# A two-layer graph kernel: rows spread by DMA, a recut turn, and x in four buffers

**Profiler page.** One profiled execution on the slowest core, in us unless ns is written; L12 is line 12 of the kernel. 1 busy time (PEld: TensorE's weight loads), 2 busy tenths in 40 slices (PEclk: granted clock), 3 DMA queues, 4 the chain that ended last, 5 costly groups with the idle time before them and its releaser, 6 DMA issues.

```text
span 1126.0 us, 21132 instructions
## 1 busy us (share of the span) xinstructions
PE 1113.2 (99%) x7440; PEld 1009.8 (90%) x7440; DVE 897.1 (80%) x2732; ACT 610.3 (54%) x1182; POOL 79.5 (7%) x107
## 2 busy tenths in 40 slices
PE   8999999999999999999999999999999999999997
PEld 5899999989999989999989999989999989999986
DVE  4777888777888777888777888777888777889765
ACT  4655556555555555555555555555555555555641
POOL 0000000000000000000000000000000000000000
PEclk9999999999999999999999999999999999999999
DMA  5001000111000110000110100111100111100001
GB/s 205 20 20 38 24 25 28 37 37 37 28 24 23 37 37 37 33 23 19 37 37 37 37 19 19 37 37 37 37 19 19 37 37 37 37 19 20 20 20 38
DMA packets 20771, 38.54 MB, mean 34 GB/s; under 512 B 1808, under 2 KB 2320, under 8 KB 20752
## 3 DMA queue, kind: packets, MB, share of 16 engines
q1 hardware_dynamic: 20752, 38.28, 9.7%
HBM read 21.50 MB, written 16.78 MB: 34 GB/s over the span
## 4 chain that ended last, share of the span: by engine, by line
PE 97%; DVE 1%; ACT 1%; DMA 1%; issue 0%; SPq 0%; POOL 0%; DVEq 0%; POOLq 0%
PE bank L290 23%; PE bank L288 23%; PE bank L289 23%; PE bank L331 5%; PE bank L333 5%; PE bank L332 5%; PE bank L295 3%; PE bank L380 2%; PE bank L341 2%; PE bank L351 2%; PE bank L407 1%; DMA xt<-in_x 1%; PE bank L425 0%; SPq L240 0%; DVE pw L824 0%
## 5 line engine op out<-in xcount | busy, mean ns | idle before, releaser
L577 ACT ACTIVATE yt<-bank,rinv_col 128x256 f32<-128x256 f32 x128 | 56.9, 473 | 186.0 <-DVE rinv_col L833 186.0
L331 PE MATMUL bank<-gt_hi,pw_hi 128*128 128x258 f32 x512 | 145.3, 284 | 0.7 <-DVE pw_lo L762 0.5
L333 PE MATMUL bank<-gt_hi,pw_lo 128*128 128x258 f32 x512 | 144.8, 283 | 0.0
L332 PE MATMUL bank<-gt_lo,pw_hi 128*128 128x258 f32 x512 | 144.5, 282 | 0.0
L721 POOL TENSOR_TENSOR rstd<-var_eps,minus_half 128x2 f32<-128x2 f32 x64 | 55.3, 865 | 939.0 <-DVE var_eps L775 939.0
L288 PE MATMUL bank<-m_hi,h2t_hi 128*128 128x512 f32 x256 | 103.9, 406 | 0.0
L839 DVE TENSOR_TENSOR x<-xt,yn 128x512 f32<-128x512 f32 x64 | 41.4, 688 | 78.1 <-ACT yn L583 78.1
L288 PE MATMUL bank<-t_hi,h2t_hi 128*128 128x512 f32 x256 | 102.6, 401 | 0.0
L290 PE MATMUL bank<-m_hi,h2t_lo 128*128 128x512 f32 x256 | 101.6, 397 | 0.0
L289 PE MATMUL bank<-m_lo,h2t_hi 128*128 128x512 f32 x256 | 101.2, 395 | 0.0
L290 PE MATMUL bank<-t_hi,h2t_lo 128*128 128x512 f32 x256 | 100.8, 394 | 0.0
(11 more groups left out here) (158 smaller groups left out, 3130.3 us busy)
## 6 DMA issues: line engine op xcount, KB each, us to landing
xt<-in_x SPq DMA_DIRECT2D x32, 512.0 KB, 3.4
out_x<-result SPq DMA_DIRECT2D x31, 512.0 KB, 2.8
stage_a<-in_wl SPq DMA_DIRECT2D x4, 256.0 KB, 3.5
stage_b<-in_wg SPq DMA_DIRECT2D x1, 1024.0 KB, 8.2
x<-in_wv SPq DMA_DIRECT2D x1, 512.0 KB, 7.7
result<-in_wv SPq DMA_DIRECT2D x1, 512.0 KB, 8.4
out_x<-result SPq DMA_DIRECT2D x2, 256.0 KB, 2.0
wcat<-in_adj_wq_wk SPq DMA_DIRECT2D x1, 258.0 KB, 6.3
```

What stands on the lines that cost most here:

```text
L331: nc.tensor.matmul(dst, pw_hi[:, j, ms], gt_hi[:, j, :], start=(j == 0), stop=False)
L332: nc.tensor.matmul(dst, pw_hi[:, j, ms], gt_lo[:, j, :], start=False, stop=False)
L333: last = nc.tensor.matmul(dst, pw_lo[:, j, ms], gt_hi[:, j, :], start=False, stop=(j == FT - 1))
L577: nc.scalar.activation(yt[:, m, :], bank[YT_BANK[m]][:, 0:C], ACT.Copy, scale=rinv_col[:, m:m + 1]).then_inc(s.yt_scaled, 1)
```

**Old kernel.**

- time, median of 3 runs: 1127.22 us (1125.67 to 1127.39)
- span of the profiled execution: 1126.0 us
- TensorE matmuls busy: 1113.2 us (99%), 7440 instructions
- VectorE busy: 897.1 us (80%)
- ScalarE busy: 610.3 us (54%)
- GpSimd busy: 79.5 us (7%)
- chain that ended last: TensorE 97%, VectorE 1%, ScalarE 1%, DMA 1%

**Reference program.**

```python
h = relu(layernorm(x))
# layer 0: attention over the 512 columns with scores leaky_relu(q + k)
q = einsum('c,bcn->bn', wq, h);  k = einsum('c,bcn->bn', wk, h)
scores = q[:, None, :] + k[:, :, None]
att = softmax(where(scores > 0, scores, 0.01 * scores), axis=-1)
agg = einsum('bcn,bmn->bcm', h, att)
x = x + relu(einsum('oc,bcm->bom', adj, agg) + bm[None, :, None])
h = relu(layernorm(x))
# layer 1: two kernels over the 256 rows, mixed by a gate
z_l = h @ W_lang.T;  z_g = h @ W_grav.T;  v = h @ W_V.T
A_l = maximum(zn @ zn.T, 0) * not_eye            # zn: rows of z_l over their norms
A_g = exp(-maximum(sq + sq.T - 2 * z_g @ z_g.T, 0) / (2 * sigma**2)) * not_eye
K = w_l * row_stochastic(A_l * adj) + (1 - w_l) * row_stochastic(A_g * adj)
x = x + (K @ v) @ W_O.T
```

**Patch.** Rows are spread by DMA: each partition writes its few numbers in one contiguous piece to a scratch tensor in memory, and the tensor is read back to all partitions. k and q's partition maximum go together (5 numbers a partition), the two norms go together (4 numbers). The exponential of the row is now taken on the whole row of 512 on every partition rather than on the column. The norms are sorted to row order by a ScalarE copy, and the shift of q moves to GpSimd. The turn is cut elsewhere: the adj product of batch a stands in the turn before (`adj_h(a, ...)` instead of `adj_h(c, ...)`), K's transposes and the mix of batch e come after the Gram halves, and both value products end the turn. x has four buffers in place of two plus two for the residual sum, which is added in place; the loop runs over four turns.

```diff
+            def write_k(c):
+                sp.wait_ge(s.q_top_done, c.n + 1)
+                sp.dma_start(k_scratch[:, :], qk[:, FT:2 * FT + 1]).then_inc(s.k_out, 16)
+            def read_k(c):
+                sp.wait_ge(s.k_out, 16 * (c.n + 1))
+                sp.dma_start(k_rows[:, :, :].rearrange("q p s -> q (p s)"),
+                             k_scratch.rearrange("p s -> (p s)").partition_broadcast(P)).then_inc(s.k_in, 16)
+            def write_norms(e):
+                sp.wait_ge(s.norms_done, (RT + 1) * (e.n + 1))
+                sp.dma_start(norm_scratch[:, :], norms[:, :, :].rearrange("p s r -> p (s r)")).then_inc(s.norm_out, 16)
+            def read_norms(e):
+                sp.wait_ge(s.norm_out, 16 * (e.n + 1))
+                sp.dma_start(norm_rows, norm_scratch.rearrange("p s -> (p s)").partition_broadcast(P)).then_inc(s.norm_in, 16)
...
+            def turn(b, norm0, load, finish):          # SyncE
+                a, e = after(b, 2), after(b, -1)
+                if norm0:
+                    write_k(a)
+                write_norms(b)
+                if norm0:
+                    read_k(a)
+                read_norms(b)
+                if finish:
+                    store(e)
+                    if load:
+                        load_x(after(e, 4))
...
-            def row_of(dst, col):
-                return nc.tensor.matmul(dst, col.broadcast_to((P, P)), ident[:, :], is_transpose=True,
-                                        start=True, stop=True)
...
+            def turn(b, norm0, finish):                # TensorE
+                a, c, e = after(b, 2), after(b, 1), after(b, -1)
                 pe.wait_ge(s.h2t_hi_done, 2 * (b.n + 1))
                 pe.wait_ge(s.h2t_lo_done, 2 * (b.n + 1))
-                values(b, 0)
-                max_q(c)
+                project(b, ul_hi, ul_lo, s.tl_done, TL_BANK, (0, 1))
+                project(b, ul_hi, ul_lo, s.tl_done, TL_BANK, (2, 3))
+                pe.wait_ge(s.gt_lo_done, FT * (c.n + 1))
+                if finish:
                     pe.wait_ge(s.v_lo_done, RT * b.n)
-                    mix(e, 0, OUT_BANK)
-                    mix(e, 1, OUT_BANK)
+                project(b, ug_hi, ug_lo, s.tg_done, TG_BANK, (0, 1))
+                project(b, ug_hi, ug_lo, s.tg_done, TG_BANK, (2, 3))
                 pe.wait_ge(s.tl_lo_done, 2 * (b.n + 1))
                 weighted(c, (0, 1))
                 weighted(c, (2,))
                 weighted(c, (3,))
+                pe.wait_ge(s.tg_lo_done, 2 * (b.n + 1))
+                half_gram(b, 0)
+                transpose_y(c)
+                half_gram(b, 1)
+                if norm0:
+                    adj_h(a, (0, 1))
+                if finish:
+                    pe.wait_ge(s.relu_done, RT * (c.n + 1))
+                    transpose_k(e)
+                turn_over(b)
+                if norm0:
+                    adj_h(a, (2, 3))
+                if finish:
+                    pe.wait_ge(s.kt_lo_done, b.n)
+                    mix(e, 0)
+                    mix(e, 1)
+                if norm0:
+                    pe.wait_ge(s.gt_lo_done, FT * a.n + 2)
+                transpose_h2(c)
+                if norm0:
+                    pe.wait_ge(s.gt_lo_done, FT * (a.n + 1))
+                values(b, 0)
                 if finish:
                     pe.wait_ge(s.added, RT * b.n)
-                half_gram(0, 0, FT // 2)
-                transpose_y(c)
-                half_gram(0, FT // 2, FT)
-                half_gram(1)
-                values(b, 1, 0, 1)
-                turn_over(b)
-                values(b, 1, 1, FT)
-                transpose_h2(c)
-                rows_norms(b)
+                values(b, 1)
...
+            def exp_row(c):                            # ScalarE
+                act.wait_ge(s.t_row_done, c.n + 1)
+                nc.scalar.activation(r_row[:, :], r_row[:, :], ACT.Exp, bias=neg_shift[:, 0:1],
+                                     scale=1 - SLOPE).then_inc(s.r_row_done, 1)
+            def sort_norms(b):
+                act.wait_ge(s.norm_in, 16 * (b.n + 1))
+                nc.scalar.copy(norm_row.rearrange("q s (r p) -> q (s r) p", p=P),
+                               norm_rows.rearrange("q (p k) -> q k p", p=P)).then_inc(s.norms_sorted, 1)
...
             def max_of_q(c):                           # VectorE
-                dve.wait_ge(s.q_row_done, c.n + 1)
-                nc.vector.reduce_max(q_max[:, :], bank[ROW_BANK][:, 0:P], AX_X).then_inc(s.q_max_done, 1)
+                dve.wait_ge(s.k_in, 16 * (c.n + 1))
+                nc.vector.reduce_max(q_max[:, :], k_rows[:, :, FT], AX_X).then_inc(s.q_max_done, 1)
+            def clamp_row(c):
                 dve.wait_ge(s.q_max_done, c.n + 1)
+                nc.vector.tensor_scalar(r_row[:, :].rearrange("q (j p) -> q p j", p=P), k_rows[:, :, 0:FT],
+                                        q_max[:, 0:1], T_MAX, ALU.add, ALU.min).then_inc(s.t_row_done, 1)
...
-                    nc.vector.tensor_tensor(x1[c.p][:, r, :], xt[c.p][:, r, :], yn[:, r, :],
+                    nc.vector.tensor_tensor(xt[c.x][:, r, :], xt[c.x][:, r, :], yn[:, r, :],
                                             ALU.add).then_inc(s.x1_done, 1)
...
+            def turn(b, norm0, finish):                # VectorE
+                c, a, e = after(b, 1), after(b, 2), after(b, -1)
                 max_of_q(c)
+                clamp_row(c)
+                if finish:
+                    low_v(e, 1)
+                low_tl(b, 0)
+                weights_p(c, 0, FT)
+                low_tl(b, 1)
                 low_p(c, 0, FT)
...
```

More of the change, by code:

```diff
@@ L30 @@
 from concourse import mybir
-Batch = namedtuple("Batch", "n p half")
+Batch = namedtuple("Batch", "n p x round")
 def after(b, k):
-    return Batch(b.n + k, (b.p + k) % 2, b.half + (b.p + k) // 2)
+    return Batch(b.n + k, (b.p + k) % 2, (b.x + k) % 4, b.round + (b.x + k) // 4)
 def graph_layers_kernel(nc, x, adj, adj_wq_wk, bm, wl, wg, wv, wo_t, gate_logit, log_sigma, out):
@@ L91, in graph_layers_kernel @@
         gate_inv = sb("gate_inv", [P, 2])
-        xt = [sb(f"xt{p}", [P, RT, N]) for p in range(2)]
-        x1 = [sb(f"x1_{p}", [P, RT, N]) for p in range(2)]
+        xt = [sb(f"xt{k}", [P, RT, N]) for k in range(4)]
         stats = sb("stats", [P, 2, RT, 6])
@@ L122, in graph_layers_kernel @@
         h2 = sb("h2", [P, RT, N])
-        h2t_hi = sb("h2t_hi", [P, FT, C], f32r)
-        h2t_lo = sb("h2t_lo", [P, FT, C], f32r)
+        h2t_hi = [sb(f"h2t_hi{p}", [P, FT, C], f32r) for p in range(2)]
+        h2t_lo = [sb(f"h2t_lo{p}", [P, FT, C], f32r) for p in range(2)]
         t_hi = sb("t_hi", [P, FT, 2, C], f32r)
         t_lo = sb("t_lo", [P, FT, 2, C], f32r)
-        v_hi = [sb(f"v_hi{i}", [P, N], f32r) for i in range(3)]
-        v_lo = [sb(f"v_lo{i}", [P, N], f32r) for i in range(3)]
+        v_hi = [sb(f"v_hi{i}", [P, N], f32r) for i in range(RT)]
+        v_lo = [sb(f"v_lo{i}", [P, N], f32r) for i in range(RT)]
         diag = sb("diag", [P, 4, P])
-        sq = sb("sq", [P, 2, RT])
+        sq_l = sb("sq_l", [P, RT])
+        norms = sb("norms", [P, 2, RT])
         sq_guard = sb("sq_guard", [P, RT])
-        rnorm = sb("rnorm", [P, RT])
-        al = sb("al", [P, RT, C])
+        rnorm, sq_g = norms[:, 0, :], norms[:, 1, :]
         dist = sb("dist", [P, RT, C])
@@ L152, in graph_layers_kernel @@
         YT_BANK = [2, 3, 4, 7]
-        Y_BANK = H2T_BANK = TL_BANK = [2, 3]
+        Y_BANK = TL_BANK = [2, 3]
+        H2T_BANK = [4, 7]
         V_BANK = TG_BANK = [0, 1]
         S_BANK = [5, 6]
-        ROW_BANK, KT_BANK = 7, 4
-        OUT_BANK, LAST_OUT_BANK = S_BANK, [2, 3]
+        KT_BANK = 2
+        OUT_BANK = [3, 2]
+        k_scratch = nc.dram_tensor("k_scratch", [P, FT + 1], f32)
+        norm_scratch = nc.dram_tensor("norm_scratch", [P, 2 * RT], f32)
         def two_tiles(t, i):
@@ L172, in graph_layers_kernel @@
         s_rows, gram = stage_a[:, 0:RT, :], stage_a[:, RT:2 * RT, :]
[L176 to L180 removed]
+        kg, norm_row, al = (stage_b[:, t, :].rearrange("p (r c) -> p r c", c=C) for t in range(3))
+        norm_rows, kmat = stage_b[:, 3, :], kl
+        wv_stage = [xt[3], result]
+        wo_stage = [t[:, :, :].rearrange("p r c -> p (r c)") for t in (dist, kl)] + [yn[:, r, :] for r in range(RT)]
         wv_hi, wv_lo = ([both_kinds(t, d) for d in range(FT)] for t in (t_hi, t_lo))
[L184 to L188 removed]
+        wo_hi, wo_lo = ([t[:, :] for t in v] + [two_tiles(h2t[1], i) for i in range(2)]
+                        for v, h2t in ((v_hi, h2t_hi), (v_lo, h2t_lo)))
+        names = """weights_in adj_in small_in wl_in0 wl_in1 wl_in2 wl_in3 wg_in wvo_in x_in0 x_in1 x_in2 x_in3 stored
             ident_zero ident_done consts_done adj_off_done wcat_split gate_exp_done gate_den_done
@@ L222, in f @@
             return t.bitcast(f32)
+        FIRST = batch(0)
         @block.sync
@@ L252, in _ @@
```

(220 more changed lines are left out.)

214 lines of the change are left out of this document (83 added, 131 removed).

**After the run.** Slower: a run takes 1.2% more time than it did.

The changed kernel takes 1140.54 us (median of 4 runs, 1135.27 to 1142.49) against 1127.22 us before: the ratio is 1.0115, with an interval of 1.009 to 1.014. It is slower by 1.2%, where 1099 us had been forecast.

A forecast was written before the change was run, and what follows sets the result against it. TensorE was taken to bound the kernel from the second turn to the next to last. From 1127.2 us, 32.5 saved over the turns and 4 added for both ends gave 1099 us, range 1090 to 1112.

The forecast's parts named there:

- TensorE bounds the kernel, and each turn sheds 1.05 us: Second turn to next to last: TensorE busy 34.00 of 34 us; removing its work saves 1.05 us a turn.
- The nine transposes and one restart: TensorE's stream, each batch: nine 128x128 row transposes removed save about 1.0 us, one restart fewer saves 0.08 us.
- The rest of the recut only reorders the products: Within each turn: beyond the removed transposes and restart, the recut only changes the products' order; no cost was charged.
- the condition that nothing new makes TensorE wait: TensorE's stream: the saving counts in full provided the change brings no new wait there; no size was given.
- the expected 32 us: Over 31 turns: savings of 1.05 us a turn come to about 32 us.
- The row's round trip is hidden in a turn: Within a turn: about 5.5 us through memory hides behind some 15 us of products, though VectorE's order is tight.
- The strongest way to a slower kernel: Every turn: row's read queues behind norms' write, VectorE's weights come 1.5 us late; 46 us more, 1145 us; slower 0.09.
- 4 us for both ends: First batch's row and last batch's norms: their round trips through memory aren't hidden, charged 4 us together.

**Why the prediction was wrong.**

The main cause: the change makes the loop body four turns long instead of two. At each loop end TensorE then stands still while its instructions are read in again, and VectorE stands still too, in part because its row lands late there. With the changed kernel's loops cut back to two turns, rows by DMA and recut turn kept, the time fell from 1140.54 to 1115.95 us, 24.6 us less and 1.0% under the kernel before. With nothing but the loops of the kernel before stretched to four turns, its time rose by 25.3 us, to 1152.66 us. Both kernels with four turns read about ten 16 KB pieces of instructions a round, both with two read none in the loop.

- **TensorE bounds the kernel, and each turn sheds 1.05 us.** Right. The nine transposes and one restart were worth 1.07 us a turn: 33.71 us became 32.64 in the ordinary turns. The prediction's own terms, 0.99 and 0.08 us, also add up to 1.07.

- **The rest of the recut only reorders the products.** This is the step that failed, and with it the condition that nothing new makes TensorE wait. The sum has no term for the loop over four turns: it took a loop end as free, as it is in the kernel before (every turn 33.71 us, no instructions read between 200 and 1000 us). The six turns behind a loop end took 35.3 to 36.2 us in the changed kernel, 18.7 us too much, and the way out of the loop another 2.9. This is most of the expected 32 us. On TensorE it shows as two idle times of 1.36 and 1.57 us marked "issue" behind the loop end at 895 us. The Trainium skill, "Runtime: NRT & Kernel Launch", section "Instruction fetch mechanics", gives TensorE an instruction store of 128 KiB filled in blocks of 16 KiB, and says that a taken branch out of the current window of two pages has to wait for the fetch of its target. The traces agree on the size and not on the window: ten pieces of 16 KB a round are more than that store, and about five, an estimate for two turns as half of ten, would fit into it, but not into two pages; yet with two turns nothing was read in the loop. The 8 KB pieces of the other queue (0.29 MB in 36) are not the page's 16 KiB.

- **Which engine loses the time.** More than one. With only TensorE looping over two turns its 16 KB reads vanished, but the kernel gained just 7.6 us (1132.94 us): TensorE then waited for VectorE, which took up the row of k only after 3.9 us. For about 2.3 us of these the row had not yet landed: the issue of its read on SyncE's queue took 2.10 us instead of 0.37, and an 8 KB piece of instructions began to be read at the same moment. For the other 1.6 us the trace gives no reason. Whose the 8 KB pieces are, and what cutting the loops of VectorE or SyncE alone would give, was not tried.

- **The row's round trip is hidden in a turn.** Right where no loop end is near: with loops of two turns VectorE waits for k's row by 0.43 us in the turn at 875 us, and TensorE doesn't wait at all. The strongest way to a slower kernel that was named was a row that comes late in every turn, with 1145 us. It came close to the time by luck: the row did come late, but only around the loop ends and on the way out of the loop, and with loops of two turns the same rows by DMA left the turns at 32.64 us.

- **4 us for both ends.** Too small. Even with loops of two turns TensorE idles 10.5 us in the head behind its first load (1.3 before), and 12.1 us in the tail in waits for other engines (4.5 before): 16.8 us, not 4. In the tail 6.6 us of it went when TensorE made these four rows and VectorE and ScalarE took the last kernels ahead of the values: the last wait fell from 7.76 to 1.18 us. How much of it is the norms' way through memory and how much the order was not tried apart. In the head it is not the row: with the first row made by TensorE the wait ahead of the first weighted product went from 2.96 only to 2.82 us. The head's other waits (1.78 us for a low part of M, 1.81 for one of the transposed h2, 1.97 for h2, read in the kernel with loops of two turns) came with the new order. Which piece of the order is to blame was not tried.

From the forecast 1099 us to the measured 1140.5 are 41.5 us: 24.6 that went with the loops of two turns, 12.8 for the ends beyond the 4 charged, and 4 us over. A lower granted clock behind the new idle times holds part of these 4: 0.83 in the head's stretch from 30 to 40 us, where it was 1.00 before.

**What to carry to other kernels.**

Count the instructions of a loop body before its unrolling is changed. A rotation over more buffers lengthens the body, and if the trace then shows reads of instructions in every round, and "issue" as the reason of idle time behind the loop end, as here, the longer body has a price: it was 25.3 us in this kernel with nothing else changed. Removing it on one engine may only uncover the next delay, as it did here, so try the shorter loop on all of them. Work that is hidden in the steady turn still costs in the first and the last, and these are to be summed from their own rows.

**What the runs showed that was not expected.**

The loop ends of the kernel before cost nothing with two turns and 3.1 to 4.7 us each with four. Part of this is the clock: behind an idle time of 2.80 us the granted clock fell to 0.77 over the next full 5 us, with products 0.22 us apart instead of 0.12, the pace of the lower of its two levels (1.2 and 2.4 GHz). Behind the changed kernel's two shorter stops (1.36 and 1.57 us) at 895 to 905 us it stayed at 1.00, and so it did behind two of the six stops with four turns (2.81 us at 213 and 2.80 us at 769 us). The length of the stop alone doesn't decide it.

Other transfers landed later, which cost no wait in the loop: loads of x after 6.4 us instead of 3.4, stores after 5.1 instead of 2.8. The added traffic is one possible reason; another is that a load of x now starts 1.6 us behind a store (893.49 and 895.09 us), where 5.4 us lay between them (403.22 and 408.64 us). This was not tried apart. In the kernel with two-turn loops a further copy of 512 KB a turn, from SBUF to SBUF, landed after 2.9 us and left the turns at 32.64 us.
